# Second attention of a convolution and attention network: two of eight key tiles weighed whole in single precision instead of one

## The chip, the cores and the metric

The kernel runs on 8 cores of one Trainium2 chip. Each core computes 4 of the 32 images by itself, with the same program. The metric is the device time of the slowest core in microseconds, as the median of several runs.

## The reference

What is computed is a chain of blocks over x of 32 images, 32 x 32 pixels, 64 channels. The change touches the fifth of them, the second full attention:

```python
t = _to_tokens(x)                                  # 32 x 1024 x 64
t = t + _L2_attn_ref(_ln_t(t))
t = t + _L2_ffn_ref(_ln_t(t), ...)
t = t + _L3_attn_ref(_ln_t(t), Wq, bq, Wk, bk, Wv, bv)
t = t + _L3_ffn_ref(_ln_t(t), ...)

def _L3_attn_ref(x, Wq, bq, Wk, bk, Wv, bv):
    q = einsum('bnf,of->bno', x, Wq) + bq
    k = einsum('bnf,of->bno', x, Wk) + bk
    v = einsum('bnf,of->bno', x, Wv) + bv
    scores = einsum('bnf,bmf->bnm', q, k) / TEMP
    alpha = softmax(scores, axis=-1)
    return einsum('bnm,bmf->bnf', alpha, v)
```

## The kernel before

A core holds its four images (n = 0 to 3) in SBUF, each as 8 tiles of 128 tokens. The work is cut into stages: `setup`, `blocks` (window attention and the gated block), `attend` (first full attention), `pool` (pooled experts), `qkv` (second full attention) and `route` (the routed experts at the end). Each stage gives every engine a set of named steps, and the table `ORDER` lists, by hand and for each engine, in which order the steps of all stages are issued. An engine runs its list in that order; between engines there are only semaphores. Steps of neighbouring stages stand mixed in the lists, so the first images of `qkv` run beside the last of `pool`, and the last image of `qkv` beside the first steps of `route`.

In `stage_attend_qkv` (L1578) a step is named by the image n and a query tile g of 128 queries. A number that has to be more exact than half precision is held as a pair of half-precision values, high and low. For each image:

- `norm` turns the normalised tokens; `proj n k` (k = 0 to 5) multiplies them with the weights. Pieces 0 to 3 make q and k in two halves of 512 tokens each (L397, L398). Pieces 4 and 5 make v, tile by tile, 65 columns for 128 keys (L1807, L1808): piece 4 the first `SPLIT` = 7 tiles, piece 5 the last one. ACT takes the high half of piece 4 to `vh` (L1719), DVE the low half to `vl` (L1666), and DVE takes piece 5 to `vf` in single precision (L1664). From n = 1 on the pieces share one bank of PSUM, and so each waits until DVE has taken the one before it.
- `range n g`: PE makes rough scores of the query tile (L1832), and DVE takes the greatest (L1688), which PE turns (`row`, L1842) and DVE lays into `qm` (L1692).
- `score n g`: PE makes the exact scores, for each of 8 key tiles one matmul of `kh` with `qx` and one of `kl` with `qm` (L1859, L1861). ACT takes the exponential of all 1024 keys to `pr`, in single precision (L1737). `pr` is a ring of four.
- `cut n g`: ACT writes the high half of the first 7 x 128 keys to `prh` (L1742), and POOL the low half to `prl` (L1761). POOL also makes the rest of the norms (L104, L111, L125).
- `weigh n g`: PE sums over the key tiles. It waits for POOL's low half, and for an even g until DVE has taken the pair before. The last key tile is weighed whole: `pr` and `vf`, single precision (L1874, one instruction, which the trace shows as two records). The first seven are weighed by halves, three matmuls each: `prh` with `vh` (L1878), `prh` with `vl` (L1879), `prl` with `vh` (L1880).
- `final n p`: DVE divides two query tiles by their sums and adds them to the tokens (L1698, L1702).

ACT's exponential of tile g waits until the low half and the weigh step of tile g - 4 are done. The lists of `ORDER` let PE run up to four score steps ahead of a weigh step. After the last one PE runs `totals` (L1558) and the mixing matmuls of `route` (L372, L373).

Of the kernel before, what the change touches and what calls it, by code (L numbers as in the profile page):

```python
# [7 lines left out]
ALU = mybir.AluOpType  # L8
# [3 lines left out]
F16 = mybir.dt.float16  # L12

P = 128
# [4 lines left out]
NT = TOK // P  # L19
# [10 lines left out]
IWS = 1.0 / WS  # L30
# [41 lines left out]
def tiles(ap, a=NT):  # L72

    return ap.rearrange("p (a b) -> p a b", a=a)
# [20 lines left out]
def norm_sumsq(nc, ln, n1, w):  # L95

    nc.vector.wait_ge(ln["squared"], n1)
    nc.vector.tensor_reduce(w["ss"], w["sq"], AX.X, ALU.add).then_inc(ln["sumsq"], 1)  # L98
# [8 lines left out]
def norm_apply(nc, ln, n1, w, engine=None):  # L107

    engine = engine or nc.vector
    engine.wait_ge(ln["rstd"], n1)  # L110
    engine.tensor_tensor(w["xn"], w["xc"], spread(w["rstd"], C), ALU.mult).then_inc(ln["normed"], 1)  # L111
# [8 lines left out]
def cut_low(nc, ln, n1, w, x, engine=None, n=C, high=0):  # L120

    engine = engine or nc.vector
    engine.wait_ge(ln["high"], n1)
    low = C - high
    engine.tensor_tensor(w["hl"][:, :, low:low + n], x[:, :, 0:n], w["hl"][:, :, high:high + n],  # L125
                         ALU.subtract).then_inc(ln["pair"], 1)
# [16 lines left out]
def take_turned(nc, ln, n1, w, bank, engine=None):  # L143

    engine = engine or nc.vector
    engine.wait_ge(ln["turned"], n1)
    if engine is nc.scalar:
        nc.scalar.activation(w["xT"], bank, ACT.Copy).then_inc(ln["xT"], 1)
    else:
        nc.vector.tensor_copy(w["xT"], bank).then_inc(ln["xT"], 1)  # L150
# [244 lines left out]
def upright(nc, net, out, xT, c, lo, hi):  # L395

    nc.tensor.matmul(out, net.wa[:, c], xT[:, lo:hi], start=True, stop=False)  # L397
    return nc.tensor.matmul(out, net.wb[:, c], xT[:, lo:hi], start=False, stop=True)  # L398
# [525 lines left out]
def piece_count(n, per, k):  # L924

    return per * n + k + 1
# [8 lines left out]
def stage_attend(net, d):  # L935
# [4 lines left out]
    VECTOR_HIGH = ()  # L940
    SPLIT = [m for m in range(NT) if m not in WHOLE]
    sb = Room(nc, net.rooms["window"])
# [3 lines left out]
    ex = sb("a2_ex", [P, RING, TOK], F32)  # L946
    exh = sb("a2_exh", [P, len(SPLIT), TOK], F16)
    rinv = [sb(f"a2_rinv{h}", [P, NT], F32) for h in range(2)]
    o = [sb(f"a2_o{h}", [P, NT, C], F32) for h in range(2)]
    exl = sb("a2_exl", [P, len(SPLIT), TOK], F16)  # L950
    shift = net.shift
# [25 lines left out]
    def low_count(at):  # L977

        i, h, m = at
        return len(SPLIT) * (2 * i + h) + len([k for k in SPLIT if k <= m])  # L980

    def high_count(at):
# [3 lines left out]
        if m in VECTOR_HIGH:  # L986
            return high_v, len(VECTOR_HIGH) * (2 * i + h) + before
        return high_s, ((len(SPLIT) - len(VECTOR_HIGH)) * (2 * i + h)
                        + len([k for k in SPLIT if k <= m]) - before)

# [587 lines left out]
def stage_attend_qkv(net, d):  # L1578

    nc, sem = net.nc, net.sem  # L1580
    RING = 4
    SPLIT = NT - 1
    wk, res = net.wk[2:4], net.res
    sb = Room(nc, net.rooms["qkv"])
    qx, kh = ([sb(f"a3_{s}{h}", [P, TOK], F16) for h in range(2)] for s in ("qx", "kh"))
# [3 lines left out]
    sb = Room(nc, net.rooms["qkv_set"])  # L1589
    kl, qm = ([sb(f"a3_{s}{h}", [P, TOK], F16) for h in range(2)] for s in ("kl", "qm"))  # L1590
    V, ONE = C + 1, C + 1
    vh, vl = ([sb(f"a3_{s}{h}", [P, NT, V + 1], F16) for h in range(2)] for s in ("vh", "vl"))
    vf = [sb(f"a3_vf{h}", [P, NT - SPLIT, V + 1], F32) for h in range(2)]
    nmax = Room(nc, net.rooms["qkv_top"])("a3_nmax", [P, NT, C + 1], F16)
    ps_a, ps_o, ps_w = net.bank(6, 2), net.bank(5), net.bank(0)
# [11 lines left out]
    PROJ, HIGHS = 6, 5  # L1607
# [4 lines left out]
    def half_of(k):  # L1612
        return slice(512 * (k % 2), 512 * (k % 2) + 512)

    def proj_bank(n, k):

        return net.bank(1 + k % HIGHS) if n == 0 else ps_w

    def turn_bank(n):
        return (ps_o if n == 0 else ps_w).bitcast(F16)  # L1620

    def held(n):

        return {**wk[n % 2], "xc": res[n][:, :, 0:C]}

    def count(n, g, lag=0):

        return NT * n + g - lag + 1

    def pair_count(n, p, lag=0):  # L1630

        return (NT // 2) * n + p - lag + 1

    def turned_max(g):
        return ps_s[0:C + 1, g % 2, 0:P]

    def past(n, g, lag):
        return NT * n + g >= lag
# [9 lines left out]
    def vector(dve):  # L1648
        def proj_low_part(n, k):
            h = n % 2  # L1650
            bank = proj_bank(n, k)
            if k < HIGHS:
                dve.wait_ge(proj_high, piece_count(n, HIGHS, k))
            else:
                dve.wait_ge(proj, piece_count(n, PROJ, k))
            if k < 2:
                part = qx[h][C:P, half_of(k)]
                ins = nc.vector.scalar_tensor_tensor(part, bank[C:P, :], IWS / TEMP, part, ALU.mult,
                                                     ALU.subtract)
            elif k < 4:  # L1660
                ins = nc.vector.scalar_tensor_tensor(kl[h][0:C, half_of(k)], bank[0:C, :], IWS,
                                                     kh[h][0:C, half_of(k)], ALU.mult, ALU.subtract)
            elif k == PROJ - 1:
                ins = nc.vector.tensor_scalar(vf[h][:, 0, 0:V], bank[:, 0:V], IWS, None, ALU.mult)  # L1664
            else:
                ins = nc.vector.scalar_tensor_tensor(vl[h][:, 0:SPLIT, 0:V], tiles(bank[:, 0:V * SPLIT], SPLIT), IWS,  # L1666
                                                     vh[h][:, 0:SPLIT, 0:V], ALU.mult, ALU.subtract)
            ins.then_inc(proj_low, 1)

        def norm(n, step):  # L1670
            h = n % 2
            n1, w = base + n + 1, held(n)
            if step == 2:
                norm_sumsq(nc, ln, n1, w)
            if step == 3 and n == 0:
                norm_apply(nc, ln, n1, w)
            if step == 4 and n == 0:
                cut_low(nc, ln, n1, w, w["xn"], n=C - 1)
            if step == 5:
                take_turned(nc, ln, n1, w, turn_bank(n))  # L1680

        def take_max(n, g):
            dve.wait_ge(ranged, count(n, g))
            if past(n, g, NT):
                dve.wait_ge(max_turned, count(n, g, NT))
            else:
                dve.wait_ge(set_up, 4)
            nc.vector.tensor_reduce(nmax[:, g, C:C + 1], ps_a, AX.X, ALU.max, negate=True).then_inc(maxed, 1)  # L1688

        def row(n, g):  # L1690
            dve.wait_ge(max_turned, count(n, g))
            nc.vector.tensor_copy(qm[n % 2][C:C + 1, P * g:P * g + P], turned_max(g)[C:C + 1]).then_inc(max_rowed, 1)  # L1692

        def final(n, p):
            h = n % 2

            dve.wait_ge(weighed, count(n, 2 * p + 1))
            nc.vector.reciprocal(rinv[:], outs[:, :, ONE]).then_inc(inverted, 1)  # L1698
            dve.wait_ge(inverted, pair_count(n, p))
            for k in range(2):  # L1700
                tile = res[n][:, 2 * p + k, 0:V]
                ins = nc.vector.scalar_tensor_tensor(tile, outs[:, k, 0:V], rinv[:, k:k + 1], tile, ALU.mult, ALU.add)  # L1702
            ins.then_inc(added, 1)

        return {"norm": norm, "proj": proj_low_part, "range": take_max, "row": row, "final": final}

    def scalar(act):
# [79 lines left out]
    def tensor(pe):  # L1787
        def project(n, k):
            h = n % 2
            xT = wk[h]["xT"]  # L1790
            if k == 0:
                pe.wait_ge(ln["xT"], base + n + 1)
            elif n:
                pe.wait_ge(proj_low, piece_count(n, PROJ, k - 1))
            elif k == PROJ - 1:
                pe.wait_ge(proj_low, 1)
            if n == 1 and k == HIGHS - 1:

                pe.wait_ge(net.pooled_ready, 4)
            if k < 4:  # L1800
                tok = half_of(k)
                last = upright(nc, net, proj_bank(n, k), xT, COLS["q3" if k < 2 else "k3"], tok.start, tok.stop)
            else:
                c = slice(COLS["v3"].start, COLS["v3"].start + V)
                for g in range(SPLIT) if k < HIGHS else (SPLIT,):
                    out, x = proj_bank(n, k)[:, V * (g % SPLIT):V * (g % SPLIT) + V], xT[:, g * P:(g + 1) * P]
                    nc.tensor.matmul(out, x, net.wa[:, c], start=True, stop=False, skip_group_check=True)  # L1807
                    last = nc.tensor.matmul(out, x, net.wb[:, c], start=False, stop=True, skip_group_check=True)  # L1808
            last.then_inc(proj, 1)
# [55 lines left out]
        def weigh(n, g):  # L1865
# [10 lines left out]
            for j in range(SPLIT):  # L1876
# [5 lines left out]
            last.then_inc(weighed, 1)  # L1882

        return {"norm": norm, "proj": project, "range": rank, "row": turn_max, "score": score,
                "weigh": weigh}

# [924 lines left out]
```

## Time and profile before

| | us |
|---|---|
| three runs, median (lowest, highest) | 391.6 (390.79, 392.4) |
| the profiled execution, its own time | 390.59 |
| its span, slowest core (the others 384.9 to 387.5) | 388.8 |
| PE busy, share of the span | 300.1, 77% |
| DVE busy | 299.0, 77% |
| ACT busy | 280.4, 72% |
| POOL busy | 240.8, 62% |
| low halves of the second attention on POOL (L1761, 32 of them) | 60.6 |
| high halves on ACT (L1742, 32) | 29.8 |

The times of the trace are counted from the first instruction of the slowest core. A line number names the line of the kernel that issued an instruction. A busy PE is a PE with a matmul somewhere in it: the record of a matmul lasts from its start to its modelled end, and the records of neighbouring matmuls overlap. `a_pr<-banks` means that the instruction writes `a3_pr` and reads PSUM; for a matmul both operands stand behind the arrow.

### The profile page before, as it was taken

The page shows a single profiled execution, that of the slowest core. Times are in us where ns is not written, and L with a number is a line of the kernel's source. Part 1 is how long each engine was busy: PE and PEld are TensorE (multiplying, and loading weights), DVE is VectorE, ACT ScalarE, POOL GpSimd, SP SyncE. Part 2 cuts the span into 40 slices and gives each one's busy share as a digit, 9 for nine tenths or more (in the row PEclk, how much of TensorE's full clock was granted, in tenths as well). Part 3 has the DMA queues.
Part 4 walks back from the last instruction along what each step waited for, and adds up shares of the span by engine and source line. Part 5 has one row for each costly group of instructions (what it writes and reads, how often), then busy time and mean ns, then how long its engine had stood idle before and what let it go on. Part 6 is the DMA issues. An engine that isn't in the chain of part 4 may idle for free.

```text
span 388.8 us, 10354 instructions; the slowest of 8 cores (384.9 to 388.8 us)
## 1 busy us (share of the span) xinstructions
PE 300.1 (77%) x4296; PEld 217.5 (56%) x4296; DVE 299.0 (77%) x567; ACT 280.4 (72%) x463; POOL 240.8 (62%) x193
## 2 busy tenths in 40 slices
PE   2359888687774568898999984669999999986661
PEld 1136555354543434685876872248987888982310
DVE  6667994879768266868369897899898898779896
ACT  2345876979585387968598943538898888968983
POOL 7652362161966959657386314225479999997974
PEclk9986996999997699999899995989999999999997
DMA  5655323101100120102010100001000000000001
GB/s 141 141 116 110 106 60 74 45 19 56 58 2 2 24 59 2 29 2 81 2 29 2 30 17 0 23 7 42 3 3 15 3 16 3 2 4 0 30 27 54
DMA packets 7977, 13.97 MB, mean 36 GB/s; under 512 B 1940, under 2 KB 3289, under 8 KB 7930
## 3 DMA queue, kind: packets, MB, share of 16 engines
q1 hardware_dynamic: 5900, 8.54, 9.3%
q10 hardware_dynamic: 2030, 4.76, 4.5%
q8 instruction: 34, 0.56, 0.6%
q14 instruction: 13, 0.11, 0.1%
HBM read 6.74 MB, written 1.05 MB: 20 GB/s over the span
## 4 chain that ended last, share of the span: by engine, by line
PE 44%; DVE 21%; ACT 12%; POOL 10%; issue 7%; DMA 4%; ACTq 1%; SPq 0%; DVEq 0%
PE banks L1155 3%; PE banks L1859 3%; PE banks L1861 3%; POOL work_rstd L104 3%; PE banks L139 2%; PE banks L1832 2%; ACT f_mixed_s L2116 2%; POOL work_hl L125 2%; PE banks L835 2%; DMA su_bias_f<-in_rpb_dram 2%; PE banks L816 2%; DVE work_xT L150 2%; PE banks L1874 1%; POOL a_prl L1761 1%; PE banks L1878 1%
## 5 line engine op out<-in xcount | busy, mean ns | idle before, releaser
L1761 POOL TENSOR_TENSOR a_prl<-a_pr,a_prh 128x896 f16<-128x896 f32 x32 | 60.6, 1912 | 25.8 <-ACT a_prh L1742 25.5
L104 POOL TENSOR_TENSOR work_rstd<-work_ss,nhalf 128x8 f32<-128x8 f32 x28 | 49.2, 1757 | 41.5 <-DVE work_ss L98 41.5
L1688 DVE TENSOR_REDUCE a_nmax<-banks 128x1 f16<-128x1024 f32 x32 | 39.1, 1221 | 2.2 <-PE banks L1832 1.2
L1085 ACT ACTIVATE a_ex<-banks,shift 128x1024 f32<-128x1024 f32 x32 | 34.7, 1108 | 6.2 <-PE banks L1142 5.9
L1737 ACT ACTIVATE a_pr<-banks 128x1024 f32<-128x1024 f32 x32 | 32.3, 1022 | 7.0 <-PE banks L1861 6.2
L125 POOL TENSOR_TENSOR work_hl<-work_xn,work_hl 128x504 f16<-128x504 f32 (+1 forms) x18 | 21.2, 1176 | 22.9 <-ACT work_hl L117 22.9
L1859 PE MATMUL banks<-a_qx,a_kh 128*128 128x128 f16 x256 | 32.2, 222 | 0.4 <-DVE a_qm L1692 0.4
L1861 PE MATMUL banks<-a_qm,a_kl 128*128 128x128 f16 x256 | 32.2, 222 | 0.0
L92 ACT ACTIVATE work_sq<-held 128x512 f32<-128x512 f32 x28 | 17.6, 629 | 18.6 <-DVE held L85 9.7
L1050 DVE TENSOR_TENSOR a_exl<-a_ex,a_exh 128x1024 f16<-128x1024 f32 x20 | 26.5, 1347 | 5.0 <-ACT a_exh L1092 5.0
L1742 ACT ACTIVATE a_prh<-a_pr 128x896 f16<-128x896 f32 x32 | 29.8, 950 | 0.4
L139 PE MATMUL banks<-half_consts,work_hl 128*128 128x128 f16 x224 | 19.5, 239 | 11.8 <-POOL work_hl L125 7.6
L1141 PE MATMUL banks<-work_xT 128*128 128x512 f16 x64 | 24.5, 383 | 4.2 <-DMA a_xTb<-work_xT 1.7
L1859 PEld LDWEIGHTS banks<-a_qx,a_kh 128*128 128x128 f16 x256 | 25.3, 99 | 3.9 <-DVE a_qm L1692 2.8
L1861 PEld LDWEIGHTS banks<-a_qm,a_kl 128*128 128x128 f16 x256 | 25.5, 99 | 0.9 <-issue 0.2
L139 PEld LDWEIGHTS banks<-half_consts,work_hl 128*128 128x128 f16 x224 | 15.5, 108 | 16.9 <-issue 9.5
L1142 PE MATMUL banks<-work_xT,a_xTb 128*128 128x512 f16 x64 | 24.5, 383 | 0.0
L150 DVE COPY work_xT<-banks 128x1024 f16<-128x1024 f16 x24 | 16.4, 685 | 10.4 <-PE banks L139 10.3
L1879 PE MATMUL banks<-a_vl,a_prh 128*128 128x66 f16 x224 | 23.9, 192 | 0.0
L1878 PE MATMUL banks<-a_vh,a_prh 128*128 128x66 f16 x224 | 23.9, 194 | 0.0
L1155 PEld LDWEIGHTS banks<-xn,a_ex 128*128 128x128 f32 x192 | 23.0, 192 | 1.5 <-ACT a_ex L1085 0.5
L111 POOL TENSOR_TENSOR work_xn<-held,work_rstd 128x512 f32<-128x512 f32 x22 | 22.9, 1042 | 1.4
(281 smaller groups left out, 1127.9 us busy)
## 6 DMA issues: line engine op xcount, KB each, us to landing
staged<-in_experts_dram ACTq DMA_DIRECT2D x8, 256.0 KB, 3.8
staged<-in_experts_dram ACTq DMA_DIRECT2D x4, 512.0 KB, 3.6
tokens<-in_x_dram SPq DMA_DIRECT2D x4, 256.0 KB, 7.1
bl_qg<-qk_high SPq DMA_DIRECT2D x8, 128.0 KB, 3.2
bl_km<-qk_high SPq DMA_DIRECT2D x16, 64.0 KB, 2.9
a_xTb<-work_xT SPq DMA_DIRECT2D x8, 128.0 KB, 2.4
out_dram<-tokens SPq DMA_DIRECT2D x4, 256.0 KB, 2.1
bl_qg<-qk_low SPq DMA_DIRECT2D x4, 128.0 KB, 3.3
```

Source lines behind the costliest of these rows:

```text
L104: nc.gpsimd.tensor_tensor(w["rstd"], w["ss"], nhalf, ALU.pow).then_inc(ln["rstd"], 1)
L125: engine.tensor_tensor(w["hl"][:, :, low:low + n], x[:, :, 0:n], w["hl"][:, :, high:high + n], ALU.subtract).then_inc(ln["pair"], 1)
L139: last = nc.tensor.transpose(bank[:, g * P:(g + 1) * P], w["hl"][:, g, 0:2 * C], ident16)
L1085: nc.scalar.activation(exps(at), ps_s[:, m % 2], ACT.Exp, bias=shift[:]).then_inc(exped, 1)
L1155: return nc.tensor.matmul(outs[ha][:, g], e[:, P * g:P * g + P], xn1[ha][:, m], start=m == 0 and g in FRESH[ha], stop=False, skip_group_ch ...
L1688: nc.vector.tensor_reduce(nmax[:, g, C:C + 1], ps_a, AX.X, ALU.max, negate=True).then_inc(maxed, 1)
L1737: nc.scalar.activation(pr[:, g % RING], ps_s[:, g % 2], ACT.Exp).then_inc(exped, 1)
L1742: nc.scalar.activation(prh[:, g % RING], pr[:, g % RING, 0:P * SPLIT], ACT.Copy).then_inc(high, 1)
L1761: nc.gpsimd.tensor_tensor(prl[:, r], pr[:, r, 0:P * SPLIT], prh[:, r], ALU.subtract).then_inc(low, 1)
L1859: nc.tensor.matmul(out, kh[h][:, keys], qx[h][:, queries], start=True, stop=False, skip_group_check=True)
L1861: last = nc.tensor.matmul(out, kl[h][:, keys], qm[h][:, queries], start=False, stop=True, skip_group_check=True)
L1878: nc.tensor.matmul(out, high_j, vh[h][:, j], start=False, stop=False, skip_group_check=True)
```

## The change

`SPLIT` goes from 7 to 6. Everything that is taken in halves then covers six key tiles (768 keys), and the last two are weighed whole: `vf` holds two tiles, piece 4 of the projection has six of them and piece 5 two, and the buffers `vh`, `vl`, `prh` and `prl` are smaller. `prh` and `prl` follow `SPLIT` by themselves, as do `cut` on ACT and POOL and the loops in `weigh`. `ORDER` is the same.

```diff
@@ stage_attend_qkv
-    SPLIT = NT - 1
+    SPLIT = NT - 2
...
-    vh, vl = ([sb(f"a3_{s}{h}", [P, NT, V + 1], F16) for h in range(2)] for s in ("vh", "vl"))
+    vh, vl = ([sb(f"a3_{s}{h}", [P, SPLIT, V + 1], F16) for h in range(2)] for s in ("vh", "vl"))
@@ proj_low_part
             elif k == PROJ - 1:
-                ins = nc.vector.tensor_scalar(vf[h][:, 0, 0:V], bank[:, 0:V], IWS, None, ALU.mult)
+                whole = NT - SPLIT
+                ins = nc.vector.tensor_scalar(vf[h][:, :, 0:V], tiles(bank[:, 0:V * whole], whole), IWS, None, ALU.mult)
@@ project
-                for g in range(SPLIT) if k < HIGHS else (SPLIT,):
+                for g in range(SPLIT) if k < HIGHS else range(SPLIT, NT):
```

One place where it moves instructions is PE's projection of v for image 0 in `qkv`, at the end of piece 4 and around piece 5. `work_xT` holds the turned tokens, `wa` and `wb` the two halves of the weights. Before:

```order
1494 L1807 MATMUL banks<-wa_56,work2_xT_85 128x65
1495 L1808 MATMUL banks<-wb_57,work2_xT_85 128x65
1496 L139 MATMUL banks<-half_consts_51,work3_hl_91 128x128 x8
1497 L1832 MATMUL banks<-a3_kh0_159,a3_qx0_157 128x512 x2
1498 L1807 MATMUL banks<-wa_56,work2_xT_85 128x65
1499 L1808 MATMUL banks<-wb_57,work2_xT_85 128x65
1500 L397 MATMUL banks<-work3_xT_92,wa_56 128x512
```

Now:

```order
1492 L1808 MATMUL banks<-wa_56,work2_xT_85 128x65
1493 L1809 MATMUL banks<-wb_57,work2_xT_85 128x65
1494 L139 MATMUL banks<-half_consts_51,work3_hl_91 128x128 x8
1495 L1833 MATMUL banks<-a3_kh0_159,a3_qx0_157 128x512 x2
1496 L1808 MATMUL banks<-wa_56,work2_xT_85 128x65
1497 L1809 MATMUL banks<-wb_57,work2_xT_85 128x65
1498 L1808 MATMUL banks<-wa_56,work2_xT_85 128x65
1499 L1809 MATMUL banks<-wb_57,work2_xT_85 128x65
1500 L397 MATMUL banks<-work3_xT_92,wa_56 128x512
```

The pair of matmuls of the seventh tile has gone from ahead of the turn (L139) and the rough scores to behind them. The lines from `whole = NT - SPLIT` on are numbered one higher. On PE the list as a whole is 96 rows shorter: in each of the 32 weigh steps the three matmuls of the seventh tile are gone, and the single-precision row counts two tiles instead of one.

## Rows read from the trace of the kernel before

**Rows 1.** The page, the span in 40 equal slices: granted TensorE clock, in tenths.

```profile
PEclk9986996999997699999899995989999999999997
```

**Rows 2.** Stretch, busy us (x instructions) of PE, PEld, DVE, ACT, POOL; clock; DMA.

```profile
283.00:349.00 66.00, 64.24 (x1168) 55.28 (x1166) 56.35 (x117) 57.11 (x72) 63.17 (x38) 1.00 0.03 7
```

**Rows 3.** PE in order of time, 302 to 304 us: start, duration.

```profile
302.13 0.22 PE L1859 MATMUL banks<-a_qx,a_kh 128*128 128x128 f16 x1
...
303.02 0.39 PE L1874 MATMUL banks<-a_vf,a_pr 128*128 128x66 f32 x2
303.25 0.19 PE L1878 MATMUL banks<-a_vh,a_prh 128*128 128x66 f16 x1
...
303.89 0.38 PE L1832 MATMUL banks<-a_kh,a_qx 128*128 128x512 f16 x1
```

**Rows 4.** PE in order of time, at 291 and at 300 us.

```profile
290.77 0.59 PE L1832 MATMUL banks<-a_kh,a_qx 128*128 128x512 f16 x2
291.52 0.22 PE L1842 MATMUL banks<-half_consts,a_nmax 128*65 128x128 f16 x1 [0.15 <-ACT a_pr L1737]
291.83 0.61 PE L139 MATMUL banks<-half_consts,work_hl 128*128 128x128 f16 x8
...
299.67 0.38 PE L398 MATMUL banks<-work_xT,wb 128*128 128x512 f16 x1
299.89 0.33 PE L1874 MATMUL banks<-a_vf,a_pr 128*128 128x66 f32 x2
300.06 0.19 PE L1878 MATMUL banks<-a_vh,a_prh 128*128 128x66 f16 x1
```

**Rows 5.** Groups of PE's instructions, 283 to 349 us: count, busy, mean, idle before.

```profile
L1859 PE MATMUL banks<-a_qx,a_kh 128*128 128x128 f16 x192 | 23.5, 219 | 0.0
...
L1878 PE MATMUL banks<-a_vh,a_prh 128*128 128x66 f16 x182 | 19.4, 194 | 0.0
...
L1832 PE MATMUL banks<-a_kh,a_qx 128*128 128x512 f16 x44 | 13.1, 379 | 0.0
L1874 PE MATMUL banks<-a_vf,a_pr 128*128 128x66 f32 x52 | 10.1, 275 | 1.1 <-DVE held L1702 1.1
```

**Rows 6.** For whom PE waited, 262 to 350 us: us, times, longest.

```profile
PE banks L1874 <- DVE held L1702: 1.1, 2, 0.8
PE banks L1874 <- POOL a_prl L1761: 0.3, 1, 0.3
```

**Rows 7.** The chain of waits, first attention: start, duration.

```profile
164.20 1.81 PE banks L1155 x16
```

**Rows 8.** The chain of waits, end of the second attention.

```profile
345.10 1.03 ACT a_pr L1737
...
347.18 1.89 POOL a_prl L1761
...
349.12 0.44 PE banks L1874 x2
...
350.98 0.95 PE banks L1558 x32
```

**Rows 9.** Groups of instructions of POOL (283 to 349 us) and ACT (262 to 349 us).

```profile
L1761 POOL TENSOR_TENSOR a_prl<-a_pr,a_prh 128x896 f16<-128x896 f32 x26 | 48.6, 1890 | 3.7 <-ACT a_prh L1742 3.4
...
L111 POOL TENSOR_TENSOR work_xn<-held,work_rstd 128x512 f32<-128x512 f32 x4 | 4.2, 1042 | 0.2
...
L1742 ACT ACTIVATE a_prh<-a_pr 128x896 f16<-128x896 f32 x31 | 28.8, 950 | 0.4
...
L1717 ACT ACTIVATE a_kh<-banks 128x512 f16<-128x512 f32 x5 | 3.0, 598 | 3.8 <-PE banks L398 3.6
```

**Rows 10.** ACT and POOL in order of time, around 290 us.

```profile
289.84 0.63 ACT L117 ACTIVATE work_hl<-work_xn 128x504 f16<-128x504 f32 x1 [0.75 <-POOL work_xn L111]
...
290.55 1.14 POOL L125 TENSOR_TENSOR work_hl<-work_xn,work_hl 128x504 f16<-128x504 f32 x1 [0.74 <-ACT work_hl L117]
```

**Rows 11.** PE in order of time, its last matmul ahead of the last weigh step.

```profile
348.58 0.19 PE L1880 MATMUL banks<-a_vh,a_prl 128*128 128x66 f16 x1
```

## The prediction

> **What bounds the kernel now.** I read the slices of the span first, for TensorE's clock: from about 262 us to 350 us (slices 28 to 36) the granted clock stays at nine tenths or more, the higher of its two levels [rows 1]. The change touches only the second attention, so I cut the span there. Between 283 and 349 us, where 26 of the 32 weigh steps lie, PE is busy for 64.24 of 66.00 us, POOL for 63.17, ACT for 57.11 and DVE for 56.35; ahead of 262 us and behind 350 us no instruction of the weigh steps runs [rows 2]. So the question is which of PE and POOL sets the pace. The change adds work to the first and takes work from the second.
>
> Busy time does not settle this. A matmul's row of 66 columns says 192 ns, but matmuls overlap, and so the distance from one start to the next has to be read. In one weigh step the seven tiles in halves take from 303.25 to 303.89 us: 21 matmuls in 0.64 us, 0.0305 us each [rows 3]. The 16 score matmuls ahead of it take from 302.13 to 303.02, 0.056 us each [rows 3], and one of 512 columns takes 0.22 us (299.67 to 299.89) [rows 4]. With the counts of the stretch [rows 5] (L1861 has as many as L1859, L1879 and L1880 as many as L1878) this gives 384 score matmuls at 0.056 = 21.5 us, 546 of the halves at 0.0305 = 16.7, 44 of 512 columns in the range step and 16 in the projection at 0.22 = 13.2, 52 records in single precision at 0.113 (from [rows 7]) = 5.9, and some 4.9 us for the small groups (54 of 128 columns 3.0, 72 narrow ones 1.9). Together they are 62 us of 66. PE is thus occupied for 94% by its own distances, and has only 4 us free. The list of PE's waits agrees: 1.1 us for DVE and 0.3 us for POOL in 88 us, and nothing longer [rows 6]. POOL ends only one of PE's waits in that list. POOL runs without a pause as well, but the ring of four lets it lag, and the ones that wait for it do so seldom. I conclude that PE sets the pace of the second attention.
>
> **The change, part by part.**
>
> 1. *PE, the weigh steps.* Each of 32 steps loses the three matmuls of one tile in halves and gains one tile in single precision (two records each; the trace has 64 for 32 tiles). The tile in halves costs 0.64 / 7 = 0.091 us [rows 3]. For the second whole tile the nearest row is the first attention, where 16 such records (eight tiles of 65 columns) take 1.81 us, 0.226 us a tile [rows 7]; in the step itself the one pair takes 0.23 us (303.02 to 303.25) [rows 3]. The lower bound is 0.17 us, a pair that follows a 512-column matmul (299.89 to 300.06) [rows 4]; the upper is 0.44 us, a pair that starts right after a wait [rows 8], which a second tile would not repeat. I take 0.226, the only row in which such tiles follow each other. So +0.135 us a step, and 32 x 0.135 = +4.3 us on PE. The Trainium skill's page "FP8 and Floating Point Precision" (TensorE Precision Notes) has true single precision at four passes through the array. By that alone the tile would be four passes against three matmuls, an estimate of +0.03 us a step and +1.0 us in all; the row of 1.81 us speaks against it.
>
> 2. *POOL, the low halves.* 896 elements take 1890 ns and 512 take 1042 [rows 9], 2.2 ns an element, so the 128 elements less save 0.28 us a step, 9.0 us in all, of which 26 x 0.28 = 7.3 us lie in the stretch where POOL is full. This takes nothing off the end by itself; it takes away what waits for POOL. I find two places on the path. Two 512-column matmuls start at 290.77 and are through at 291.21, but the next starts at 291.52, released by an exponential that stood behind ACT's wait of 0.75 us for POOL's normalisation; the turn behind it starts at 291.83 instead of 291.58, when POOL's work_hl has ended [rows 4, 10]. Together 0.56 us, and POOL is by then earlier by two steps, which is 0.56 us as well. I count it as gone. The other place is the tail, under 5.
>
> 3. *ACT, the high halves.* From 950 ns for 896 elements and 598 for 512 [rows 9] an element costs 0.92 ns: 0.12 us a step, 3.8 us in all. With 57.11 us busy of 66 ACT has room already [rows 2], so this frees what was free, except in the tail.
>
> 4. *Pieces of the projection.* Piece 4 has six tiles and piece 5 two: the same 14 + 2 = 16 matmuls in another split, 2 matmuls or 0.06 us later in the first and as much earlier in the second. DVE's copy of the single-precision values doubles from 65 to 130 columns and its low-half op shrinks by as many, ACT's shrinks too. Each is within 0.1 us per image; their cover is that PE runs other steps between the pieces. If that cover were gone, four images would cost 0.4 us, which I keep for the range. The memsets lie before the stage. No DMA, no queue and no wait changes.
>
> 5. *The tail.* The last score ends at 345.10; then come the exponential (1.03 us), the high half, and from 347.18 the low half (1.89 us), and the last weigh starts at 349.12 [rows 8]. PE is ready 0.50 us earlier (348.58 plus one matmul of 0.03) [rows 11]. The chain over ACT and POOL shrinks by 0.12 + 0.28 = 0.40 us, to 348.72; the three weigh steps that PE does meanwhile grow by 0.41 us. PE is then the later one, at 348.61 + 0.41 = 349.02, and the last weigh starts 0.10 us earlier and lasts 0.135 longer. So the last four steps cost +0.04 us and not 0.54. The route stage begins when that weigh and DVE's two operations are done (350.98) [rows 8], and it is moved as a whole.
>
> The sum: 28 steps x 0.135 = 3.78, less 0.56, plus 0.04: **+3.3 us**. Against the profiled execution (390.59 us, span 388.8) that is 393.9. This execution is 1.0 us under the median of 391.6, so against the median the forecast is **394.9 us**, 0.8% slower. About 0.5%, 2.0 us, is what a measurement of this kernel can tell from no change.
>
> Bounds: if PE's every free microsecond in the stage closed, 4 us in the stretch and 0.8 ahead of it, the sum would be 4.3 - 4.8 = -0.5 us; but DVE's return of a pair (1.1 us of PE's waits) and the latency from PE over ACT and DVE back to PE stay. If nothing closed, +4.3 us, and with 0.4 of point 4, +4.7.
>
> **The rivals.**
>
> *POOL sets the pace, and the kernel is faster.* For it: POOL is busy for 63.17 of 66 us [rows 2]. If each step followed POOL, the stretch would shrink by 7.3 us, to 384.3 us. The Trainium skill's page "Perfetto Trace Analysis" (Identifying the Most-Contended Engine) asks to judge PE by its weight loads and not by matmul busy time, and the other engines by occupancy; here that is 55.28 against 63.17 us [rows 2], POOL first, which is this rival. Against it: the distances, by which PE has 4 us free, and that POOL ends one wait of PE of 0.3 us. It decides only if over 6.3 us of PE's time in the stage were waits for POOL (4.3 for the added work and 2.0 to be seen). Chance 0.04.
>
> *Gain and loss nearly cancel.* The second tile costs the lower bound of 0.17 us, so 32 x 0.079 = 2.5 us, and of PE's free time 1.7 us closes (0.56 as above, and some 1.1 of latencies that are shorter with earlier halves): +0.8, 392.4 us. For it: one row has 0.17 us. Against it: there the pair follows a matmul of 512 columns, and a second whole tile has none ahead of it. Chance 0.16.
>
> *More than the sum.* The tail and the place at 291 us give nothing back, and point 4 costs 0.4: +4.7, 396.3 us. For it: the step order was kept, and the waits behind longer steps can fall on others. Chance 0.20.
>
> *The change does not do what it says.* The instruction lists show 96 matmuls of the halves fewer on PE and 6 x 65 and 2 x 65 columns on DVE; nothing else sets them. I leave it out.
>
> **How the numbers follow.** The forecast's chance is 0.60. Its own range is 393.6 to 395.9, by the run-to-run spread of 390.79 to 392.4. The range reaches from the second rival's 392.4 to the third's 396.3. Slower by over 0.5% (above 393.6) are the forecast and the third, 0.80; within 0.5% the second, 0.16; faster the first, 0.04.
>
> **What would show it.** Per step two pairs of single precision in about 0.45 us and then 18 matmuls in 0.55; the first to the last weigh, 87 us apart before, some 3.3 us further apart; PE's distances still filling over 95% of the stretch; POOL's low halves at about 1.61 us and POOL idle for over 10 us of it, waiting for ACT; the span from the last weigh to the end unchanged. The prediction is wrong if the second tile costs under 0.17 us, if the stretch gets shorter though PE's work grows, or if the route stage changes its length.

## The result, and the profile after

The changed kernel takes 394.0 us in the median of 8 runs; the kernel before takes 390.87 us over its 8 runs. The ratio is 1.0075, with a 95% interval from 1.0045 to 1.0105: it is slower by three quarters of a per cent, some 2.9 us. Two of the eight executions of the changed kernel (397.2 and 427.2 us) were slow ones with a lower clock on one die, which the kernel before has at times too; the ratio leaves them out, and without them the median is 393.6 us, 2.7 us over before. The profiled execution took 394.1 us with spans of 387.6 to 392.3 us.

A time of one execution moves by more than a microsecond from core to core and run to run. One stretch inside it does not, and so most of what follows is measured in it: from the first matmul of the first weigh step to the first matmul of the totals, which follows the last weigh step. The rows below are core 0 of the kernel before: the first weigh step's start (PE in order of time: start, duration) and, from the chain of waits, the end of the stage.

```profile
259.61 0.33 PE L1874 MATMUL banks<-a_vf,a_pr 128*128 128x66 f32 x2
```

```profile
342.30 1.03 ACT a_pr L1737
...
344.38 1.90 POOL a_prl L1761
...
346.32 0.44 PE banks L1874 x2
...
348.18 0.95 PE banks L1558 x32
```

The stretch is 348.18 - 259.61 = 88.57 us. Its 8 cores have 88.54 to 88.57. The same for the changed kernel:

```profile
258.81 0.56 PE L1875 MATMUL banks<-a_vf,a_pr 128*128 128x66 f32 x4
```

```profile
346.44 0.49 DVE held L1703 x2
...
346.97 0.66 PE banks L1875 x4
...
348.18 0.47 PE banks L1875 x4
...
349.99 0.95 PE banks L1558 x32
```

This is 349.99 - 258.81 = 91.18 us, on 6 of 8 cores 91.17 to 91.20 and on two 92.75 (these are told of in the last section). From the totals to the end it is 37.8 us on 8 cores before and 37.8 to 38.1 now. So the change costs **+2.62 us**, all of it ahead of the totals; the route stage is moved as a whole.

The windows view of that stretch, before and after (busy us and instructions of PE, PEld, DVE, ACT, POOL, then the granted clock), answers to [rows 2]:

```profile
core 0: us, PE busy (x) PEld busy (x) DVE busy (x) ACT busy (x) POOL busy (x), PEclk, DMA share, GB/s
259.60:348.18 88.58, 85.55 (x1616) 74.31 (x1615) 74.91 (x166) 74.64 (x93) 74.88 (x45) 1.00 0.04 10
```

```profile
258.80:349.99 91.19, 88.93 (x1585) 78.16 (x1583) 74.57 (x166) 71.89 (x93) 68.41 (x45) 1.00 0.04 10
```

POOL is busy for 6.5 us less and ACT for 2.8 less, and the stretch is longer all the same. PE is busy for 3.4 us more. The groups of the changed kernel (count, busy, mean) answer to [rows 5, 9]:

```profile
L1762 POOL TENSOR_TENSOR a_prl<-a_pr,a_prh 128x768 f16<-128x768 f32 x31 | 51.4, 1670 | 22.4 <-ACT a_prh L1743 22.3
...
L1743 ACT ACTIVATE a_prh<-a_pr 128x768 f16<-128x768 f32 x31 | 25.5, 842 | 0.3
...
L1879 PE MATMUL banks<-a_vh,a_prh 128*128 128x66 f16 x192 | 21.0, 194 | 0.0
...
L1875 PE MATMUL banks<-a_vf,a_pr 128*128 128x66 f32 x128 | 19.5, 275 | 1.1 <-DVE held L1703 1.1
```

There are 128 records in single precision where there were 64, and 192 of each kind of half where there were 224. The low half takes 1670 ns in the mean where it took 1904 on this core. One weigh step of the changed kernel, PE in order of time, beside [rows 3]:

```profile
300.27 0.61 PE L1875 MATMUL banks<-a_vf,a_pr 128*128 128x66 f32 x4
300.72 0.19 PE L1879 MATMUL banks<-a_vh,a_prh 128*128 128x66 f16 x1
...
301.27 0.59 PE L1833 MATMUL banks<-a_kh,a_qx 128*128 128x512 f16 x2
```

The two whole tiles take 0.45 us (300.27 to 300.72), and the 18 matmuls of the halves 0.55 us. Over all 32 steps the shortest pair of whole tiles is 0.392 us and the shortest single one before was 0.169, so the second tile adds 0.223 us; a tile in halves takes 0.645 / 7 = 0.092. The step is 0.131 us longer, 4.2 us in 32 steps. The stretch grew by 2.62. The experiments ask where the other 1.6 us went.

### The profile page after: what moved, and what is told of

Read it like the earlier page. It is cut to its first block, busy times and chain, and to the rows that moved or that the text cites. A ratio compares the mean times of both kernels' runs of the same rounds, so it can differ in the third digit from the quotient of the medians.

```text
span 392.3 us, 10290 instructions; the slowest of 8 cores (387.6 to 392.3 us)
## 1 busy us (share of the span) xinstructions
PE 306.7 (78%) x4264; PEld 223.1 (57%) x4264; DVE 298.6 (76%) x567; ACT 277.9 (71%) x463; POOL 234.3 (60%) x193
## 3 DMA queue, kind: packets, MB, share of 16 engines
HBM read 6.74 MB, written 1.05 MB: 20 GB/s over the span
## 4 chain that ended last, share of the span: by engine, by line
PE 49%; DVE 20%; ACT 11%; POOL 9%; issue 6%; DMA 4%; ACTq 0%; SPq 0%; DVEq 0%; POOLq 0%
PE banks L1875 4%; PE banks L1860 3%; PE banks L1155 3%; PE banks L1862 3%; PE banks L1833 3%; POOL work_hl L125 3%; POOL work_rstd L104 3%; PE banks L139 2%; ACT f_mixed_s L2117 2%; PE banks L835 2%; PE banks L816 2%; PE banks L1879 2%; PE banks L1880 2%; DVE work_xT L150 2%; PE banks L1881 2%
## 5 line engine op out<-in xcount | busy, mean ns | idle before, releaser
L1762 POOL TENSOR_TENSOR a_prl<-a_pr,a_prh 128x768 f16<-128x768 f32 x32 | 53.4, 1681 | 36.3 <-ACT a_prh L1743 36.1
L139 PE MATMUL banks<-half_consts,work_hl 128*128 128x128 f16 x224 | 19.5, 239 | 11.7 <-POOL work_hl L125 7.9
L1743 ACT ACTIVATE a_prh<-a_pr 128x768 f16<-128x768 f32 x32 | 26.3, 844 | 0.4
L139 PEld LDWEIGHTS banks<-half_consts,work_hl 128*128 128x128 f16 x224 | 15.5, 108 | 16.7 <-issue 9.3
L1155 PE MATMUL banks<-xn,a_ex 128*128 128x65 f32 x192 | 23.8, 276 | 0.1
L2117 ACT ACTIVATE f_mixed_s<-banks,f_gates 128x64 f32<-128x64 f32 x98 | 22.8, 419 | 0.0
```

The costliest lines, as they stand in the source:

```text
L139: last = nc.tensor.transpose(bank[:, g * P:(g + 1) * P], w["hl"][:, g, 0:2 * C], ident16)
L1155: return nc.tensor.matmul(outs[ha][:, g], e[:, P * g:P * g + P], xn1[ha][:, m], start=m == 0 and g in FRESH[ha], stop=False, skip_group_ch ...
L1762: nc.gpsimd.tensor_tensor(prl[:, r], pr[:, r, 0:P * SPLIT], prh[:, r], ALU.subtract).then_inc(low, 1)
L2117: ins = nc.scalar.activation(mixed_s[:, h, e, g // 2], ps_e[:, g % BANKS, C * e:C * e + C], ACT.Identity, scale=gates[q][h][:, g, e:e + 1] ...
```

## The experiments

All were compared by their stretch on 8 cores, and the first six by the ratio of their times too. Where a kernel leaves work out, it is said. By their times alone the second and third experiment can't be told from the kernel before, as their intervals hold 1; their stretches can.

```
                                   PE work   POOL, ACT   stretch   time against before
                                   (us)      cut tiles   (us)      (95% interval)
e3 before, three matmuls less      -2.9      7           87.37     0.9985 (0.9963-1.0007)
before                              0        7           88.56     1
e1 PE's part alone                 +4.2      7           91.42     1.0073 (1.0048-1.0098)
e4 after, second whole tile out    -2.9      6           86.31     0.9960 (0.9939-0.9980)
e2 relief alone                     0        6           87.76     0.9981 (0.9954-1.0007)
after                              +4.2      6           91.18     1.0075 (1.0045-1.0105)
e5 three whole tiles               +8.4      5           95.03     1.0242 (1.0186-1.0297)
e6 before, eight tiles cut          0        8           93.3*     1.0146 (1.0118-1.0174)
e7 two whole in the last step only (+0.3)    7 (last 6)  88.58

* on the two cores at the higher clock throughout; 93.8 to 94.1 on six (see there)
```

**e1_pe_part_alone: only PE's part of the change.** ACT and POOL still cut seven tiles; the seventh is not read.

```diff
+    CUT = NT - 1
-    prh, prl = (sb("a3_" + s, [P, RING, P * SPLIT], F16) for s in ("prh", "prl"))
+    prh, prl = (sb("a3_" + s, [P, RING, P * CUT], F16) for s in ("prh", "prl"))
...
-            nc.scalar.activation(prh[:, g % RING], pr[:, g % RING, 0:P * SPLIT], ACT.Copy).then_inc(high, 1)
+            nc.scalar.activation(prh[:, g % RING], pr[:, g % RING, 0:P * CUT], ACT.Copy).then_inc(high, 1)
...
-            nc.gpsimd.tensor_tensor(prl[:, r], pr[:, r, 0:P * SPLIT], prh[:, r], ALU.subtract).then_inc(low, 1)
+            nc.gpsimd.tensor_tensor(prl[:, r], pr[:, r, 0:P * CUT], prh[:, r], ALU.subtract).then_inc(low, 1)
```

> The changed kernel, but ACT and POOL still cut the halves of seven key tiles (the seventh is cut and not read), so only PE's part of the change is made. Measure: the time, and the stretch from the first weigh step to the totals matmuls, 88.56 us before and 91.18 us with the whole change. Theory (PE sets the pace): PE's added work comes through without the relief, stretch 92.2 to 92.8 us, time 3.5 to 4.2 us over before. Rival (POOL sets the pace): POOL's work is as before, so the stretch stays within 1 us of 88.56.

Measured: 91.41 to 91.42 us on all cores, +2.86, and a ratio of 1.0073. The rival is out: POOL had all its old work, and yet the stretch grew. But the theory's numbers missed too. It is shorter than 92.2, and so PE's 4.2 us are hidden in part even without any relief.

**e2_relief_alone: only ACT's and POOL's part.** PE reads the sixth tile's halves twice, so its work is that of before; the output lacks the seventh key tile's own weights.

```diff
+    CUT = NT - 2
-    prh, prl = (sb("a3_" + s, [P, RING, P * SPLIT], F16) for s in ("prh", "prl"))
+    prh, prl = (sb("a3_" + s, [P, RING, P * CUT], F16) for s in ("prh", "prl"))
...
+                i = min(j, CUT - 1)
-                high_j, low_j = (s[:, g % RING, P * j:P * j + P] for s in (prh, prl))
+                high_j, low_j = (s[:, g % RING, P * i:P * i + P] for s in (prh, prl))
```

(The two lines of ACT and POOL are changed as in the first experiment.)

> The kernel before, but ACT and POOL cut the halves of six key tiles only; PE does the same number of matmuls as before and reads the sixth tile's halves again in place of the seventh's (the seventh key tile's weights are thus wrong). Only the relief of ACT and POOL is made. Theory (PE sets the pace): the place at 291 us and the tail give back some 1.0 us, stretch 87.3 to 88.0 us. Rival (POOL sets the pace): the stretch shrinks by 5 to 7 us, to 81.5 to 83.5.

Measured: 87.76 us, -0.80, as the theory had it and far from the rival. In the windows view the stretches of the two experiments (the first, then the second) stand so:

```profile
260.72:352.13 91.41, 89.15 (x1585) 78.15 (x1584) 74.68 (x166) 74.78 (x93) 75.25 (x45) 1.00 0.04 10
```

```profile
258.80:346.60 87.80, 85.29 (x1619) 74.38 (x1618) 74.60 (x166) 71.92 (x94) 67.97 (x45) 1.00 0.04 10
```

POOL's busy time is 75.25 us in one and 67.97 in the other, and PE's goes the other way; the stretch goes with PE. Taken together, the parts give 2.86 - 0.80 = 2.06 us, but the change costs 2.62. The relief is worth 0.80 us with PE's old work and 0.24 us with its new (91.42 to 91.18). The two parts close some of the same waits. The clearest is the place of [rows 4]. PE in order of time there, before, with the relief alone, with PE's part alone, and with both:

```profile
287.95 0.59 PE L1832 MATMUL banks<-a_kh,a_qx 128*128 128x512 f16 x2
288.71 0.22 PE L1842 MATMUL banks<-half_consts,a_nmax 128*65 128x128 f16 x1 [0.17 <-ACT a_pr L1737]
289.03 0.61 PE L139 MATMUL banks<-half_consts,work_hl 128*128 128x128 f16 x8
```

```profile
287.11 0.59 PE L1833 MATMUL banks<-a_kh,a_qx 128*128 128x512 f16 x2
287.59 0.22 PE L1843 MATMUL banks<-half_consts,a_nmax 128*65 128x128 f16 x1
287.71 0.61 PE L139 MATMUL banks<-half_consts,work_hl 128*128 128x128 f16 x8
```

```profile
290.02 0.59 PE L1834 MATMUL banks<-a_kh,a_qx 128*128 128x512 f16 x2
290.49 0.22 PE L1844 MATMUL banks<-half_consts,a_nmax 128*65 128x128 f16 x1
290.69 0.61 PE L139 MATMUL banks<-half_consts,work_hl 128*128 128x128 f16 x8
```

```profile
288.13 0.59 PE L1833 MATMUL banks<-a_kh,a_qx 128*128 128x512 f16 x2
288.60 0.22 PE L1843 MATMUL banks<-half_consts,a_nmax 128*65 128x128 f16 x1
288.73 0.61 PE L139 MATMUL banks<-half_consts,work_hl 128*128 128x128 f16 x8
```

In each fence the first row is a pair of 512-column matmuls that takes 0.43 us, the second the transposed maxima, the third the turn. Before, the second comes 0.33 us late (288.71 where 287.95 + 0.43 = 288.38) and the turn another 0.26. With the relief the lateness is 0.05 and 0.06. With PE's part alone it is 0.04 and 0.14: PE has become slower by itself, arrives later, and finds POOL and ACT done. With both it is 0.04 and 0.07.

**e3_before_less_three and e4_after_less_whole: PE work taken away on either side.** The third leaves the seventh tile's three matmuls out of the kernel before, the fourth the second whole tile out of the changed one; their output lacks that tile's part of the sum.

```diff
@@ e3, weigh
-            for j in range(SPLIT):
+            for j in range(SPLIT - 1):
...
-                last = nc.tensor.matmul(out, low_j, vh[h][:, j], start=False, stop=(j == SPLIT - 1),
+                last = nc.tensor.matmul(out, low_j, vh[h][:, j], start=False, stop=(j == SPLIT - 2),
@@ e4 (against the changed kernel), weigh
-            for j in range(SPLIT, NT):
+            for j in range(SPLIT, NT - 1):
```

> The kernel before, but PE leaves out the three matmuls of the seventh key tile in each weigh step (its part of the sum is missing); ACT and POOL cut as before. PE has 32 x 0.092 = 2.9 us less to do and POOL the same. Theory (PE sets the pace, POOL close behind with 2.8 us idle of 66): stretch shorter by 1.5 to 2.9 us, 85.7 to 87.1. Rival (POOL sets the pace): under 0.5 us shorter.

> The changed kernel, but PE leaves out the second whole key tile in each weigh step (its part of the sum is missing); all else as in the changed kernel. It prices that tile in place: by the distances of the changed kernel's trace 32 x 0.223 = 7.1 us less PE work. Theory (PE sets the pace, POOL far behind after the relief): stretch 84.0 to 85.5 us against 91.18. Rival (something else, DVE or the exchange between the engines, holds the stretch near 88): over 87 us.

Measured: 87.37 us for the one, 86.31 for the other. Both lie between theory and rival. With 2.9 us less to do, PE's end comes only 1.19 us earlier, and 4.87 us earlier for 7.1 us less in the other. With the relief, the stretch against PE's work is 86.31 at -2.9, 87.76 at 0, 91.18 at +4.2 us: a microsecond of PE costs 0.50 us in the first step and 0.81 in the second. Without the relief it is 0.41 and 0.68. So PE did set the pace, but with other engines' answers so close behind that it was not alone.

What the third experiment gains in the stretch it gives back behind it: from the totals to the end it takes 38.6 to 38.9 us on its eight cores, where the kernel before takes 37.8. The granted clock of its core 0 falls there:

```profile
340.00:344.00 4.00, 2.69 (x61) 2.44 (x60) 3.66 (x14) 2.10 (x4) 3.86 (x4) 1.00 0.00 0
344.00:348.00 4.00, 3.14 (x56) 2.19 (x57) 2.42 (x12) 1.26 (x2) 3.13 (x4) 0.78 0.00 2
348.00:352.00 4.00, 3.51 (x12) 1.06 (x10) 3.04 (x6) 3.40 (x17) 1.21 (x2) 0.79 0.02 4
```

In the kernel before it stays at 1.00 up to 364 us. The last section comes back to this.

**e5_three_whole: one tile further.**

```diff
-    SPLIT = NT - 2
+    SPLIT = NT - 3
```

> SPLIT one further down: three key tiles whole, five in halves. Against the changed kernel PE gets another 32 x (0.223 - 0.092) = 4.2 us, POOL and ACT another 9.0 and 3.8 us of relief. So far a PE microsecond cost 0.5 us when PE had 2.9 us less to do, and 0.8 us over the first 4.2 us more. Theory (PE's idle time is what absorbs it, and it is nearly used up): this step costs 3.7 to 4.2 us, stretch 94.9 to 95.4 us, time about 4 us over the changed kernel. Rival (a fixed share of added PE work is hidden, 20% or more): stretch 94.5 us or less.

Measured: 95.01 to 95.03 us, +3.85 over the changed kernel, for 4.2 us of PE work: 0.92 us for each. The theory holds and the rival of a fixed share is out. The time does not fit as well: it is 1.0242 of before (1.0186 to 1.0297), some 6.5 us over the changed kernel where about 4 was expected. The four executions took 396.5, 397.6, 400.9 and 400.9 us. In the two long ones the slowest core, at 398.3 and 398.1 us, had a mean granted clock of 0.913 and 0.918, in the two short ones (395.6 and 394.4 us) 0.943 and 0.948; where in the span the clock was lower is not on record.

**e6_cut_eight: more work for POOL and ACT, none for PE.** In the kernel before, `CUT = NT`, with the lines of the first experiment; the eighth tile's halves are not read.

> The kernel before, but ACT and POOL cut the halves of all eight key tiles (the eighth is not read). PE's work is as before; POOL gets 32 x 0.28 = 9.0 us more, 7.3 of them in the stretch of 66 us in which it has 2.8 us idle, ACT 3.8 us more. Theory (POOL is the second bound, just behind PE): POOL now sets the pace, stretch 3 to 5 us longer, 91.5 to 93.5 us. Rival (the ring of four hides POOL's work): under 1 us longer.

Measured: 93.28 and 93.29 us on cores 1 and 5, +4.7, inside the range that I gave. On the other six cores it is 93.8 to 94.1, and these are not at one clock: there the granted clock falls to its lower level 2.0 to 3.0 us ahead of the totals and stays there into the next stage. From the totals to the end all eight cores need 0.5 to 0.9 us more than before. So 4.7 us is the price at the higher clock, and the rest goes with the fall. For whom PE waited on core 1 (us, times, longest), the windows view of its stretch, the end of its chain of waits, and four microseconds ahead of the totals of core 0, whose clock fell:

```profile
PE banks L1875 <- POOL a_prl L1762: 3.1, 6, 1.0
...
PE banks L139 <- POOL work_hl L125: 0.5, 1, 0.5
```

```profile
259.99:353.26 93.27, 87.08 (x1616) 74.29 (x1614) 76.03 (x166) 77.85 (x93) 81.97 (x45) 1.00 0.04 10
```

```profile
340.92 10.44 POOL a_prl L1762 x5
351.36 0.04 issue
351.40 0.44 PE banks L1875 x2
```

```profile
350.00:354.00 4.00, 2.51 (x46) 2.23 (x43) 2.18 (x5) 0.00 (x0) 3.92 (x3) 0.73 0.02 6
```

PE now waits for POOL's low half 6 times and for 3.1 us, where it did so once and for 0.3 us before (core 0, as in [rows 6]); PE's busy share of the stretch falls from 96.6% (85.55 of 88.58) to 93.4% (87.08 of 93.27). ACT got more work too, 3.8 us, but the last five low halves run on POOL one after the other for 10.44 us, without a wait for ACT between them, and PE's last weigh step starts when they end. The step from seven to eight tiles costs 4.7 us, and the one from six to seven 0.8. The kernel before stands at the corner: POOL was not its pace, but with one tile more it would have been.

**e7_last_step_only: two whole tiles in the one step where POOL is late.** It is the kernel before with `SPLIT - 1` tiles in halves for image 3, query tile 7, and a `vf` of two tiles.

```diff
+    def in_halves(n, g):
+        return SPLIT - 1 if (n, g) == (B - 1, NT - 1) else SPLIT
...
+            m = P * in_halves(n, g)
+            nc.gpsimd.tensor_tensor(prl[:, r, 0:m], pr[:, r, 0:m], prh[:, r, 0:m], ALU.subtract).then_inc(low, 1)
...
-                for g in range(SPLIT) if k < HIGHS else (SPLIT,):
+                for i, g in enumerate(range(SPLIT) if k < HIGHS else (SPLIT - 1, SPLIT)):
...
+            split = in_halves(n, g)
+            for j in range(split, NT):
```

> The kernel before, but in the very last weigh step (image 3, query tile 7) two key tiles are weighed whole and six cut, in all others one and seven; the copy in single precision holds two tiles for every image (2 more matmuls per image in the projection). If the tail is as the prediction has it (the chain over ACT and POOL is 0.50 us later than PE), the last weigh starts 0.40 us earlier and lasts 0.13 us longer: stretch 88.56 - 0.27 + 0.1 to 0.2 for the eight added matmuls = 88.3 to 88.5 us. Rival (PE or DVE is the later one there): 88.7 us or more.

Measured: 88.56 to 88.61 us, no gain. The chain of waits at its end (core 0):

```profile
343.36 0.49 DVE held L1706 x2
...
343.90 0.44 PE banks L1881 x2
...
344.98 0.65 PE banks L1881 x4
...
346.96 0.95 PE banks L1558 x32
```

The last weigh step starts 1.08 us after the one before it (344.98, 343.90), where it was 1.42 in the kernel before (346.32 and 344.90), and it goes on to the totals in 1.98 us instead of 1.86. So the tail gave 0.22 us. The stretch did not shrink by it, and so it missed the forecast of 88.3 to 88.5 without reaching the rival's 88.7: from the first weigh step to the last but one it takes 85.52 us (258.38 to 343.90) where it took 85.29 (259.61 to 344.90), 0.23 us more. Two more matmuls stand in each image's projection. Those of the first image lie ahead of the stretch, so there are six in it, and not eight as I had counted, or 0.18 us at 0.03 each; that the 0.23 us are theirs is likely and not measured by itself. What POOL's lateness in the tail is worth is thus known and is too little to build on.

**e8_after_again: the changed kernel once more.**

> The changed kernel once more, for the clock: in its first profile two of eight cores had 3.4 us at the lower clock level at 273 to 278 us and a stretch of 92.75 us, the other six 91.18. If that hangs on where such a core's run stands to the clock's own rhythm, some cores show it again or none, and the others keep 91.18 within 0.05; if the change made it by something in its order, the same stretch shows it on most cores.

Measured: 91.17 to 91.19 us on 7 cores, 92.74 on one. The stretch repeats within 0.02 us, and the longer one is on another core (see the last section).

## Why the prediction was right, and where it missed

*PE sets the pace: right, with a limit.* PE's work alone moved the stretch by +2.86 us and POOL's relief alone by -0.80. But the limit was not seen: the prediction took each microsecond of PE at its full price, less two places. The experiments price it at 0.4 to 0.5 us below the old load, 0.7 to 0.8 over the change and 0.92 beyond it.

*The price of the tile: right.* Forecast +0.135 us a step (0.226 less 0.091) and 4.3 us; measured 0.131 (0.223 less 0.092) and 4.2. The row of the first attention [rows 7] was the right one, and the lower bound of 0.17 was not reached. The Trainium skill's page "FP8 and Floating Point Precision" (TensorE Precision Notes) counts four passes for true single precision, against three matmuls for the halves; this trace does not agree with that as a price: 0.223 us is as much as 7.3 matmuls of the same width in half precision, at 0.0305 us each.

*The relief of POOL: a little too large.* Forecast 0.28 us a step, from 2.2 ns an element; measured 0.24 (median 1648 against 1891 ns). The slope came from operations of different tensors. ACT's 0.12 was 0.11. As forecast, POOL has over 10 us free between 283 and 349 us, where it is busy for 55.81 of 66.00 us now (core 0).

*What is given back: this is the term that was mis-sized.* The prediction had 0.56 us back at one place and 0.50 us in the tail, both because POOL is earlier, and sum +3.3 us. Measured is +2.62: of 4.2 us, 1.6 came back. PE's pauses over 60 ns in the stretch, worked out from the starts on core 0 with the distances of [rows 3, 4] (and the usual distance of each narrower form), add up to 6.0 us before, 4.7 in the first experiment and 4.6 after. So 1.3 us close by PE's added work alone and 0.1 by the relief, which is worth another 0.1 in pauses under 60 ns (91.42 to 91.18 in all). The place at 291 us closed as forecast, but POOL's relief was not needed for it: of its 0.59 us, 0.18 are left with PE's part alone and 0.11 with the relief alone or with both. The tail gave its 0.50 us. What the prediction put at nothing are the other pauses, some 0.6 us together (1.6 less 0.48 and 0.50): short exchanges of PE with ACT and DVE. The pause ahead of the last piece of such an exchange, a projection matmul (L397, at 315.6 us on core 0 before), is 0.27 us before and 0.15 after, and 0.15 with PE's part alone. The prediction had 4 us of PE's time free by the distances, but looked for what would close in the list of waits, which has under 2 us in 88 [rows 6]. That list counts only time with no matmul record open, and a record of the halves reaches 0.16 us beyond the next one's start (194 ns against 30.5).

*The tail: right.* The prediction had the chain over POOL at 0.50 us behind PE, and PE 0.41 us later with the change. On the changed kernel the last weigh step follows the one before it (346.97) at 348.02 in order of time, after that step's own 1.05 us and without a wait, as in the forecast; the four last steps cost next to nothing. After the totals nothing moved.

*The rivals.* "POOL sets the pace" had a chance of 0.04 and fell with the second experiment. Its rule, the page "Perfetto Trace Analysis" (Identifying the Most-Contended Engine) of the Trainium skill, which judges PE by its weight loads and the others by occupancy, would have put POOL first, at 63.17 of 66 us against 55.28 [rows 2]; the runs disagree, since that engine's relief was worth 0.8 us and PE's added work cost 2.86. Yet the sixth experiment shows how near it was: with 12% more of POOL's low-half time (65.5 us for 31 of them against 58.4), POOL sets the pace. "Gain and loss nearly cancel" was nearer than I thought: its second half, that over a microsecond of latencies closes, is what happened, only with the tile at its full price. At 4.2 - 1.6 the sum lies between that rival and the forecast. "More than the sum" is out: both places gave back what they were to give.

The time of 394.0 us lies 0.9 under the forecast of 394.9. The kernel before is at 390.87 over more runs and not at 391.6, which is 0.7 less, and the sum was 0.7 us too large; against that the medians are 3.1 us apart and the stretch 2.6. Most of that last difference comes from the two long executions in the median: without them it is 2.7 us. That the forecast came within a microsecond is thus in part luck: two errors of 0.7 us add up to 1.4, and 0.5 us of it came back by the median.

## What to carry to other kernels

When work moves from one full engine to another, price it by the distance from start to start on the engine that gets it, and find out by how much that engine is really free: added work closes its own small waits first (here 1.3 of 4.2 us), and work taken from the other engine then finds the same waits closed, so the two gains don't add. Two engines at 94% and 96% are a corner: a tile more on either side costs 2.9 or 4.7 us in the stretch, while taking work from one of them gave only 0.8 or 1.2 us and taking it from both 2.25 (86.31 against 88.56). Look beyond the stretch as well: the 1.2 us were mostly lost again in the next stage, where the clock fell. A part that stands at the same length on all cores, from one instruction to another, shows 0.02 us where the time of the whole shows 1.

## What the runs showed of the hardware that I had not expected

A matmul in single precision with 66 columns costs as much as seven in half precision: 0.223 us a tile against 0.0305 us a matmul.

Work taken from PE, or more of it given to POOL, can cost time in the stage behind. In the ten profiles the granted clock of 21 cores falls to its lower level (1.2 GHz) around the totals, from 3.0 us ahead of them to 1.4 behind, for 3.4 or 6.8 us: on all eight of the third experiment and of the sixth, on three of the fourth, and on one each of the second and seventh. On these 21 cores the time from the totals to the end is 38.2 to 38.9 us, on the other 59 it is 37.8 to 38.1. So such a fall costs 0.4 to 1.1 us there. In the third experiment PE was busy for 2.69 us of the four up to 344.00, ahead of the fall, and in the kernel before for 2.90 of the four that lie as far ahead of its totals (342.30 to 346.30), without a fall; in the sixth it stood waiting for POOL. The difference between the first two is small, and what decides is not shown. On no core of the changed kernel, of the kernel before, or of the first and fifth experiment does it happen there.

The clock can fall in the midst of the stage too. On two of eight cores of the changed kernel, and on one of eight when it was run again, it fell for 3.4 us, always 13.5 us behind the first weigh step, and the stretch was 1.56 us longer. On the 64 cores of the other eight profiles it did not. The windows view of such a core, and what its PE did:

```profile
core 4: us, PE busy (x) PEld busy (x) DVE busy (x) ACT busy (x) POOL busy (x), PEclk, DMA share, GB/s
268.00:272.00 4.00, 3.95 (x93) 3.36 (x90) 3.32 (x8) 3.57 (x5) 1.65 (x1) 1.00 0.11 26
272.00:276.00 4.00, 4.00 (x78) 4.00 (x75) 1.90 (x7) 3.33 (x8) 1.02 (x1) 0.66 0.02 4
276.00:280.00 4.00, 4.00 (x96) 3.51 (x94) 2.80 (x9) 1.37 (x2) 2.22 (x2) 0.91 0.02 4
```

```profile
271.07 1.75 PE L1522 MATMUL banks<-f_pooled,w 128*128 128x4 f16 x64
...
272.68 0.64 PE L1875 MATMUL banks<-a_vf,a_pr 128*128 128x66 f32 x4
...
274.05 1.10 PE L1875 MATMUL banks<-a_vf,a_pr 128*128 128x66 f32 x4
```

PE had matmuls in it all the time; 64 of them, of 4 columns each, ran from 271.07 us, and two weigh steps followed, of which the second took 1.10 us for its four records in single precision instead of 0.6. With eight cores and the slowest one counting, such a fall adds up to 1.56 us to the time of an execution.

On those three cores the clock had risen 3.5 to 3.6 us ahead of the first weigh step, and on the other 13 cores of the changed kernel 3.8 to 5.5 us ahead; so where the step stood to the clock's rise seems to decide between the cores. It is not all: five cores of other kernels, one of them of the kernel before, had 3.5 to 3.6 us as well and no fall. The first experiment, with the same work on PE, had its shortest at 3.7 us and none. What in the changed kernel makes the fall possible stays open.
